# Four residual graph layers: statistics of two units on VectorE, hidden units on ScalarE and GpSimd alone, two partial sums, no loops

## The diff under test

VectorE forms no hidden units. Of every eight groups ScalarE forms 11 units (6 before) and GpSimd 53 (54 before). In three of four pairs VectorE takes the sum of squared deviations of the pair's first two units with one interleaved batch-norm-statistics instruction (256 elements, which are read straight from PSUM), and ScalarE squares 14 units instead of 16. ScalarE goes through the first group's second bank first, then waits for the statistics, then goes on. Two partial sums replace four, which drops the first of two folding steps. All loops are unrolled, and the helper that followed a wait with a semaphore increment is gone.

```diff
+PARTIALS = 2
-CYCLE = 4
-ON_ACT = ((0,), (0,), (0,), ())
-ON_DVE = ((), (1,), (), (0,))
+CYCLE = 8
+ON_ACT = ((0,), (0, 1), (0,), (0,), (0, 1), (0,), (0,), (0, 1))
+PAIR_STATS = (True, True, True, False)
...
+        def paired(k):
+            return PAIR_STATS[(HEAD + k) % CYCLE // 2]
...
+        def stats_before(m):
+            return sum(PAIR_STATS[i % len(PAIR_STATS)] for i in range(m))
...
-                for u in range(len(on_act(k)) + len(on_dve(k)), UG):
+                for u in range(len(on_act(k)), UG):
...
             def act_pair(it, k):
                 more = k + RING < BODY or not isinstance(it, int) or it < ITERS - 1
-                for e in range(2):
-                    for q in range(2):
-                        squares(group_at(it, k + e), k + e, q)
+                squares(group_at(it, k), k, 1, range(QUAD))
+                act.wait_ge(pair_stats, stats_before(group_at(it, k) // 2 + 1))
+                squares(group_at(it, k), k, 0, range(2 * paired(k), QUAD))
+                squares(group_at(it, k + 1), k + 1, 0, range(QUAD))
+                squares(group_at(it, k + 1), k + 1, 1, range(QUAD))
                 if more:
-                    act_hidden(group_at(it, k + RING), k + RING)
+                    act_hidden(group_at(it, k + RING), k + RING, on_act(k + RING)[:1])
                 deviation(it * (BODY // 2) + (HEAD + k) // 2, k)
                 if more:
-                    act_hidden(group_at(it, k + RING + 1), k + RING + 1)
+                    act_hidden(group_at(it, k + RING), k + RING, on_act(k + RING)[1:])
+                    act_hidden(group_at(it, k + RING + 1), k + RING + 1, on_act(k + RING + 1))
...
-            with act.Fori(0, ITERS - 1) as it:
+            for it in range(0, ITERS - 1):
...
+            def unit_pair_stats(g, k):
+                dve.wait_ge(z_ready, 2 * g + 1)
+                nc.vector.bn_stats(VAR[:, slot(k) * UG:slot(k) * UG + 2, :].rearrange("p u w -> p (u w)"),
+                                   PS[:, bank_at(k, 0), 0:2 * P].rearrange("p (u l) -> p l u", u=2)).then_inc(pair_stats, 1)
...
-                        if u % 2 == 0:
-                            dve.wait_ge(summed, g * UG + (i - QUAD + 2))
-                        ins = nc.vector.scalar_tensor_tensor(out=UP[:, h, u, :], in0=z,
-                                                             scalar=W[:, pslot(k), w:w + 1], in1=UP[:, h, u, :],
+                        dve.wait_ge(summed, g * UG + (i - PARTIALS + 1))
+                        ins = nc.vector.scalar_tensor_tensor(out=part, in0=z, scalar=W[:, pslot(k), w:w + 1], in1=part,
                                                              op0=ALU.mult, op1=ALU.add)
...
             def pair(it, k):
...
                 if later:
-                    sums(before, k - 1, 1, (0, 1))
+                    sums(before, k - 1, 1, (0,))
                 inverse(m, k)
                 if later:
-                    sums(before, k - 1, 1, (2,))
+                    sums(before, k - 1, 1, (1, 2))
                 weights(m, k)
                 if later:
                     sums(before, k - 1, 1, (3,))
                 dve.wait_ge(weight_ready, m + 1)
                 sums(g, k, 0)
-                if later and first_unit(k) == 0:
-                    fold(before, k - 1)
-                if k + 1 + RING < BODY or not isinstance(it, int) or it < ITERS - 1:
-                    hidden(group_at(it, k + 1 + RING), k + 1 + RING)
                 sums(g, k, 1)
+                if (k + 2 < BODY or it < ITERS - 1) and paired(k + 2):
+                    unit_pair_stats(group_at(it, k + 2), k + 2)
                 if later and first_unit(k) == 0:
                     keep_u(before, k - 1)
                 sums(group_at(it, k + 1), k + 1, 0)
```

More of the change, by code:

```diff
@@ L95, in gnn_stack @@
         GAMR = sb("GAMR", [P, P])
-        RAMP = sb("RAMP", [P, P // (CYCLE * UG), 3]); SENT = sb("SENT", [P, 1])
+        RAMP = sb("RAMP", [P, GPG + 2 * 3]); SENT = sb("SENT", [P, 1])
         DIAGE = sb("DIAGE", [P, P])
@@ L125, in gnn_stack @@
         JUNK = sb("JUNK", [P, BANKS // 2, QUAD, P], BF16)
-        UP = share(RINGS + SLOTS * CW, GRING * QUAD * P).rearrange("p (h u l) -> p h u l", h=GRING, u=QUAD)
+        UP = share(RINGS + SLOTS * CW, GRING * PARTIALS * P).rearrange("p (h u l) -> p h u l", h=GRING, u=PARTIALS)
         AROWS = sb("AROWS", [P, GRING, QUAD * P], BF16)
         PBS = sb("PBS", [P, GRING, P]); NAS = sb("NAS", [P, GRING, P]); ADJS = sb("ADJS", [P, GRING, P])
-        VAR = sb("VAR", [P, RING, UG]); STD = sb("STD", [P, 2, 2 * UG])
+        VAR = sb("VAR", [P, RING * UG, 3]); STD = sb("STD", [P, 2, 2 * UG])
         RSTD = sb("RSTD", [P, 2, 2 * UG]); W = sb("W", [P, 2, 2 * UG])
-        FOLD = sb("FOLD", [P, 2, P])
         PS = ctx.enter_context(nc.psum_tensor("PS", [P, 8, 512], F32))
@@ L148, in all_steps @@
                 step(0, q)
-            with eng.Fori(1, ROUNDS) as r:
+            for r in range(1, ROUNDS):
                 for q in range(SLOTS):
@@ L173, in on_act, with formed @@
             return ON_ACT[(HEAD + k) % CYCLE]
[L175 to L181, removed]
+        def paired(k):
+            return PAIR_STATS[(HEAD + k) % CYCLE // 2]
+        def formed(g):
+            return sum(len(ON_ACT[i % CYCLE]) for i in range(g + 1))
+        def stats_before(m):
+            return sum(PAIR_STATS[i % len(PAIR_STATS)] for i in range(m))
         def gslot(k):
@@ L198, in cols4 @@
             return t[:, bass.ds(n * NB, NB)].rearrange("p (b o) -> p b o", o=1).broadcast_to([P, NB, P])
-        weights_in = sem("weights_in"); passed = sem("passed")
+        weights_in = sem("weights_in")
         const_step = sem("const_step"); pool_const = sem("pool_const"); ident_ready = sem("ident_ready")
@@ L225, in gnn_stack @@
         staged = [sem(f"staged{b}") for b in range(GRING)]
-        hid_ready = sem("hid_ready"); pool_hid = sem("pool_hid"); act_hid = sem("act_hid"); z_ready = sem("z_ready")
+        pair_stats = sem("pair_stats"); pool_hid = sem("pool_hid"); act_hid = sem("act_hid"); z_ready = sem("z_ready")
         squared = sem("squared"); std_ready = sem("std_ready"); rstd_ready = sem("rstd_ready")
-        weight_ready = sem("weight_ready"); summed = sem("summed"); folded = sem("folded"); u_kept = sem("u_kept")
+        weight_ready = sem("weight_ready"); summed = sem("summed"); u_kept = sem("u_kept")
         deg_ready = sem("deg_ready"); deg_root = sem("deg_root"); dinv_ready = sem("dinv_ready")
@@ L239, in gnn_stack @@
         WEIGHT_LOADS = 17
-        def wait_apart(eng, semaphore, count):
-            eng.wait_ge(semaphore, count)
-            eng.sem_inc(passed, 1)
         block = ctx.enter_context(nc.Block())
@@ L278, in _ @@
                 sp.sem_inc(a_stored[c], 16)
-            with sp.Fori(1, ROUNDS) as r:
+            for r in range(1, ROUNDS):
                 for c in range(SLOTS):
@@ L310, in next_graph @@
             def next_graph(b, h):
-                wait_apart(sp, summed, b * P - (GRING - 1) * P)
+                sp.wait_ge(summed, b * P - (GRING - 1) * P)
                 load_graph(b, h)
                 load_rows(b, h)
-            with sp.Fori(1, GRAPHS // GRING) as t:
+            for t in range(1, GRAPHS // GRING):
                 for h in range(GRING):
@@ L348, in _ @@
             pool.wait_ge(const_step, 3)
-            nc.gpsimd.affine_select(out=RAMP[:], in_=RAMP[:], compare_op=ALU.not_equal, fill=0.0, base=0,
-                                    pattern=[[-CYCLE * UG, P // (CYCLE * UG)], [-UG, 3]],
+            nc.gpsimd.affine_select(out=RAMP[:, 0:GPG], in_=RAMP[:, 0:GPG], compare_op=ALU.not_equal, fill=0.0, base=0,
+                                    pattern=[[-UG, GPG]], channel_multiplier=1).then_inc(pool_const, 1)
+            nc.gpsimd.affine_select(out=RAMP[:, GPG:], in_=RAMP[:, GPG:], compare_op=ALU.not_equal, fill=0.0,
+                                    base=-(UG + 1), pattern=[[-CYCLE * UG, 2], [-3 * UG, 3]],
                                     channel_multiplier=1).then_inc(pool_const, 1)
@@ L371, in beta_term @@
             def beta_term(n, c, k):
-                wait_apart(pool, ln[1].h, n + 1)
+                pool.wait_ge(ln[1].h, n + 1)
                 nc.gpsimd.tensor_tensor(T1[c][:], rows4(BETAR), cols4(S, n), ALU.mult).then_inc(beta_prod, 1)
             def beta_add(n, c, k):
-                wait_apart(pool, beta_prod, n + 1)
+                pool.wait_ge(beta_prod, n + 1)
                 nc.gpsimd.tensor_tensor(chunk(X, n), chunk(X, n), T1[c][:], ALU.add).then_inc(beta_added, 1)
@@ L393, in pool_hidden @@
                 if first_unit(k) == 0:
-                    wait_apart(pool, staged[gslot(k)], turn(g, k) * 48 + 48)
-                for u in range(len(on_act(k)) + len(on_dve(k)), UG):
+                    pool.wait_ge(staged[gslot(k)], turn(g, k) * 48 + 48)
+                for u in range(len(on_act(k)), UG):
                     j = first_unit(k) + u
@@ L401, in pool_pair @@
```

(92 more changed lines are left out.)

## The program it belongs to

```python
h = relu(layernorm(x)); x = x + relu(adj @ (h @ W) + b)        # layer 0
h = relu(layernorm(x))                                         # layer 1
hi = h @ W1[:128]; hj = h @ W1[128:]
hid = relu(hi[:, :, None, :] + hj[:, None, :, :] + b1)         # [64, 128, 128, 128]
y = layernorm(hid @ W2 + b2) * gamma + beta                    # over the last axis
x = x + einsum('bij,bijh->bih', adj, y)
...                                                            # layers 2 and 3: one or two products a graph
```

## Baseline

| What | Value |
|---|---|
| profiled execution, its own time | 2897.08 us |
| its span in the profile | 2895.4 us |
| TensorE busy | 2654.5 us (92%) |
| VectorE busy | 2640.5 us (91%) |
| ScalarE busy | 2656.7 us (92%) |
| GpSimd busy | 2569.3 us (89%) |
| granted TensorE clock, mean | 0.965 |

### One profiled run, no edit

One profiled execution on the slowest core, in us unless ns is written; L12 is line 12 of the kernel. 1 busy time (PEld: TensorE's weight loads), 2 busy tenths in 40 slices (PEclk: granted clock), 3 DMA queues, 4 the chain that ended last, 5 costly groups with the idle time before them and its releaser, 6 DMA issues.

```text
span 2895.4 us, 90432 instructions
## 1 busy us (share of the span) xinstructions
PE 2654.5 (92%) x19809; PEld 2370.3 (82%) x19809; DVE 2640.5 (91%) x10717; ACT 2656.7 (92%) x18147; POOL 2569.3 (89%) x7022
## 2 busy tenths in 40 slices
PE   5789999999999999999999999999999999999978
PEld 4578888888888888888888888888888888888867
DVE  6869899999989989999998998999899899899988
ACT  6889999999999999999999999999999999999956
POOL 3599999999999999999999999999999999999732
PEclk9999999999999999999999999999999999999979
DMA  3310000000000000000000000000000000000012
GB/s 98 102 29 10 11 10 11 7 10 11 10 11 7 10 11 10 11 7 10 11 10 10 8 11 11 10 9 9 10 11 10 7 11 11 11 10 21 2 34 69
DMA packets 96483, 49.98 MB, mean 17 GB/s; under 512 B 30673, under 2 KB 95825, under 8 KB 95825
## 3 DMA queue, kind: packets, MB, share of 16 engines
q1 hardware_dynamic: 95824, 42.83, 5.4%
HBM read 23.93 MB, written 10.49 MB: 12 GB/s over the span
## 4 chain that ended last, share of the span: by engine, by line
POOL 62%; PE 12%; issue 9%; ACT 9%; DVE 6%; DMA 1%; SPq 0%; ACTq 0%; POOLq 0%; DVEq 0%
POOL ARENA L397 62%; ACT JUNK L523 6%; PE PS L914 6%; DVE ARENA L704 4%; PE PS L839 3%; PE PS L905 1%; ACT ARENA L450 1%; DMA ARENA<-in_adj 1%; ACT ARENA L509 1%; PE PS L950 1%; PE PS L875 0%; POOL ARENA L364 0%; PE PS L874 0%; DVE RSTD L685 0%; SPq L274 0%
## 5 line engine op out<-in xcount | busy, mean ns | idle before, releaser
L397 POOL TENSOR_SCALAR ARENA<-NAS,PBS 128x128 f32<-128x128 f32 x6912 | 2451.4, 377 | 116.6 <-PE PS L914 116.6
L523 ACT ACTIVATE JUNK<-PS 128x128 bf16<-128x128 f32 x8192 | 2187.3, 453 | 134.1 <-PE PS L914 134.1
L704 DVE SCALAR_TENSOR_TENSOR ARENA<-PS,W,ARENA 128x128 f32<-128x128 f32 x7936 | 2148.1, 332 | 43.1 <-issue 43.0
L523 ACT ACTIVATION_READ_ACCUMULATOR JUNK<-PS 128x1 f32 x8192 | 2133.3, 386 | 0.0
L914 PE MATMUL PS<-NW2C,ARENA 128*128 128x128 f32 x14848 | 2023.3, 278 | 0.0
L914 PEld LDWEIGHTS PS<-NW2C,ARENA 128*128 128x128 f32 x14848 | 1951.7, 195 | 50.2
L905 PE MATMUL PS<-AROWS,SEL 128*128 128x512 bf16 x2048 | 796.3, 389 | 95.6 <-DVE ARENA L704 84.3
L509 ACT ACTIVATE ARENA<-NAS,PBS 128x128 f32<-128x128 f32 x768 | 450.2, 600 | 0.4 <-POOL ARENA L368 0.4
L914 PE MATMUL PS<-W2C,ARENA 128*128 128x128 f32 x1536 | 321.5, 292 | 56.8 <-issue 48.2
L914 PEld LDWEIGHTS PS<-W2C,ARENA 128*128 128x128 f32 x1536 | 255.2, 192 | 139.9 <-issue 99.5
L905 PEld LDWEIGHTS PS<-AROWS,SEL 128*128 128x128 bf16 x2048 | 199.3, 97 | 200.1 <-DVE ARENA L704 158.4
(11 more groups left out here) (86 smaller groups left out, 863.4 us busy)
## 6 DMA issues: line engine op xcount, KB each, us to landing
ARENA<-in_adj SPq DMA_DIRECT2D x32, 256.0 KB, 3.6
a_scratch<-ARENA SPq DMA_DIRECT2D x16, 384.0 KB, 3.5
AROWS<-a_scratch SPq DMA_DIRECT2D x64, 96.0 KB, 2.0
X<-in_x SPq DMA_DIRECT2D x16, 256.0 KB, 3.7
PBS<-PB SPq DMA_DIRECT2D x64, 64.0 KB, 1.8
NAS<-NA SPq DMA_DIRECT2D x64, 64.0 KB, 2.1
ADJS<-in_adj SPq DMA_DIRECT2D x64, 64.0 KB, 1.9
out_x<-X SPq DMA_DIRECT2D x16, 256.0 KB, 2.4
```

Of the source, the lines that this page charges most:

```text
L397: ins = nc.gpsimd.tensor_scalar(HID[:, slot(k), u, :], NAS[:, gslot(k), :], PBS[:, gslot(k), j:j + 1], -BIG, ALU.min, ALU.max)
L523: ins = nc.scalar.activation(JUNK[:, b % (BANKS // 2), u, :], PS[:, b, u * P:u * P + P], ACT.Square, accum_out=VAR[:, slot(k), i:i + 1])
L704: ins = nc.vector.scalar_tensor_tensor(out=UP[:, h, u, :], in0=z, scalar=W[:, pslot(k), w:w + 1], in1=UP[:, h, u, :], op0=ALU.mult, op1=AL ...
```

## Expected

A ScalarE-VectorE cycle was taken to bound: 3 x 7.25 + 5.05 = 26.8 us per four pairs instead of 20.1, about 860 us over 128 cycles, less 20 to 50 us given back: 3720 us, range 3570 to 3830 us.

## Timing with the edit

The kernel now needs 22.6% more time.

The kernel became slower: 3557.59 us (median of four runs, 3554.55 to 3559.54) against 2901.75 us measured beside it (2899.64 to 2904.84). The ratio is 1.2258, with a 95% interval of 1.2237 to 1.2279, so the change costs 656 us.

A forecast was written before the change was run, and what follows sets the result against it.

The forecast's parts named there:

- The cycle, and slower by far: Pair stage: ScalarE waits early for statistics VectorE takes late, adding about 860 us; slower by over 0.2%, chance 0.93.
- The size of a turn: Pair with statistics, from ScalarE's deviation to its next deviation through VectorE's statistics: 7.25 us.
- From the deviation's start to the inverse's: First stretch of a pair with statistics, from ScalarE's deviation to VectorE's inverse: 0.60 us.
- From the inverse to the end of the statistics: VectorE's eleven sums 2.94 us, inverse and weights 0.30, statistics 0.41, a signal 0.1: 3.75 us.
- Ten squares and a hidden unit: ScalarE's work after the wait: ten squares at 0.25 us and one hidden unit of 0.40 us: 2.90 us.
- The fourth pair: The one pair in four without statistics has no such wait and stays at about 5.05 us.
- A gain of 20 to 50 us from unrolled loops and the shorter end of a graph: Unrolled loops and the shorter chain at graph ends may give back 20 to 50 us.
- GpSimd's 45 us off the path: GpSimd loses 128 of 6912 units, worth 45 us if nothing else bound; forecast to be off the path.
- The strongest way to the other side: Statistics come early enough that ScalarE never waits, saving GpSimd's 45 us: about 2855 us; faster by over 0.2%, chance 0.05.

## Looking back

### Why the prediction was right in kind and 162 us too high

The main cause: the change closes a cycle between ScalarE and VectorE. VectorE takes the statistics of the next pair only after its present pair's inverse and the eleven sums behind it; that inverse cannot start before ScalarE's deviation; and ScalarE waits for the statistics after four squares, with ten more still to do before the next deviation. So the two engines stand in line instead of side by side, for 6.69 us in three pairs of four, where a pair took 5.02 us before. The profile shows 742.5 us of ScalarE's squares waiting for the statistics. That this is the cause is shown by one change: with ScalarE taking the first bank last, so that it waits after twelve squares and not after four, and nothing else altered, the kernel took 2835.2 us instead of 3557.6.

Point by point:

- **The cycle, and slower by far.** Right. Moving the statistics ahead of four of the eleven sums took 391 us off (3166.9 us), 1.0 us for each of 384 pairs with statistics; and leaving the statistics out but keeping a wait at the same place, for the sums behind which they stood, left the kernel at 3619.2 us, against 2936.8 us without that wait. So it is the place of the wait in the two orders, not the statistics instruction. The Trainium skill, page "PSUM — Partial Sum Buffer", section "Engine vs sequencer instructions", says that the queues of ScalarE and VectorE are strictly first in, first out. The trace agrees: ScalarE stood for 2.18 us at this wait, with squares of other banks behind it that did not need the statistics.
- **The size of a turn: 7.25 us forecast, 6.68 us measured.** This is the step that failed, and it is one of size: all three terms of the sum were too large, together by 0.57 us, over 384 pairs 219 us too much.
  - From the deviation's start to the inverse's, 0.60 us was taken and 0.40 is measured. The stretch it was read from was no measure of it, since VectorE's ten sums ran there from 1501.49 for 2.67 us, to 1504.16, just when the inverse started. But the figure itself was true of the kernel before: one pair earlier VectorE stood idle for the deviation, and the distance is 0.60 us too. It became shorter in two steps, which the kernel without statistics and without their wait separates, because its ScalarE does not pause: there it is 0.49 us (rows below the list). So 0.11 us went with the rest of the change; the loops and the helper behind the wait are among what is gone, but no run separates them. The other 0.09 us went where ScalarE pauses in each turn: the deviation's record takes 0.46 us in its unbroken run and 0.37 us here, behind a pause and ten squares.
  - From the inverse to the end of the statistics, with the signal to ScalarE, 3.75 us was forecast and 3.43 + 0.04 measured. Eleven sums took 2.76 us, not 2.94: they start 0.258 us apart, and the 0.267 forecast was the 2.67 us of ten sums divided by ten, which counts the end of the last one, where the next overlaps it. Inverse and weights took 0.25 us, not 0.30. The signal took 0.04 us; the 0.1 put for it stood on no row. The statistics were right, 0.42 us for 0.41.
  - Ten squares and a hidden unit were 2.81 us, not 2.90. The hidden unit is all of it: 0.29 us behind a pause, where 0.40 had been read from an unbroken run.
- **The fourth pair: 5.05 us forecast, 5.20 measured.** 128 x 0.15 = 19 us too little. ScalarE sets this pair: sixteen squares of 0.25 us, three hidden units of about 0.30 and the deviation make 5.12 us from deviation to deviation, and the inverse, behind sixteen squares, follows 0.08 us later than in the pair before.
- **A gain of 20 to 50 us from unrolled loops and the shorter end of a graph.** No row stood behind it, and where it was looked for nearly none of it appears: outside the pair stage the kernel took 2901.75 - 2568 = 334 us before (GpSimd's row, its waits included, gives the stage 2568 us) and 3557.59 - 3235 = 323 us after (128 times four pairs in 25.27 us). Inside the stage the 0.11 us between deviation and inverse are 42 us over 384 pairs; whether the loops made them is open. The forecast took 40 us off for this gain, which hid part of the miss above: without it, it would have been 3761 us, 203 us too high.
- **GpSimd's 45 us off the path.** Right: GpSimd's part of the chain fell from 62% to 0%, and it waited 878 us for TensorE, which waited for VectorE. TensorE's mean granted clock, 0.938 after and 0.965 before, is no cause either: TensorE holds 4% of the chain and waited 671 us for VectorE, and with the statistics four sums earlier the clock was 0.994 while the kernel still took 3166.9 us.
- **The strongest way to the other side: ScalarE never waits for the statistics, about 2855 us.** It did not happen in this kernel. The kernel with the first bank last comes close to it: it took 2835 us, 56 us less than the kernel before beside it, where 45 less had been put. That the sizes are near is luck, for the 45 us were GpSimd's lighter load, and GpSimd holds 0% of that kernel's chain, VectorE's own work 59%. The gain was within reach, and the order of ScalarE's squares threw away about 720 us.

The rows behind the distance from deviation to inverse, of the kernel before (0.60 us) and of the one without statistics and without their wait (0.49 us):

```profile
1498.94 0.45 ACT L515 ACTIVATE STD<-VAR,EPSC 128x16 f32<-128x16 f32 x1
1499.54 0.25 DVE L685 RECIPROCAL RSTD<-STD 128x16 f32<-128x16 f32 x1 [0.29 <-ACT STD L515]
...
1506.63 0.46 ACT L512 ACTIVATE STD<-VAR,EPSC 128x16 f32<-128x16 f32 x1
1507.12 0.25 DVE L682 RECIPROCAL RSTD<-STD 128x16 f32<-128x16 f32 x1 [0.81 <-ACT STD L512]
```

Why ScalarE waits ahead of the first bank at all, instead of only ahead of the deviation: the two engines read the same PSUM bank. The Trainium skill, page "PSUM — Partial Sum Buffer", section "PSUM bank collisions raise a hardware error", says that two engines must not access one bank in the same quadrant of partitions at once, reads included. No run here shows it, because every kernel keeps the two reads apart. Here the cheap way was to come to the shared bank last: ScalarE's squares then stood idle for 41.9 us instead of 771.8.

### What to carry to other kernels

Before one engine hands a piece of work to another, write down the turn: from the point where engine A releases B, through all that stands ahead of the piece in B's order, back to A's wait, and on to A's next release. If that sum is longer than the work of the fullest engine, the gain in work is lost, however small the piece; here a piece of 0.42 us, badly placed, made each pair that has it 1.67 us longer. The cure is in the order: take the result late in the waiting engine's order or make it early in the other's. For the sum use distances from start to start, and read them where the engine has paused as it will pause in the new order: ScalarE's hidden unit and deviation, which took 0.40 and 0.49 us in an unbroken run, took 0.29 and 0.40 us where ScalarE had waited in the same turn.

### What the runs showed that was not expected

The batch-norm statistics over 256 elements, read in an interleaved way straight from PSUM, took 421 ns, about as long as the plain addition of 256 elements in SBUF took before (0.41 us), and the sums after it started 0.34 us behind it; it replaces two squares of 0.25 us on ScalarE. In an unbroken run the records of ScalarE's squares lengthen one by one (over the ten squares behind the wait from 0.28 to 0.34 us) while their starts stay 0.25 us apart; why is not shown. Without the statistics and without the wait the kernel took 2936.8 us, with them in the better order 2835.2 us, so this use of the instruction pays although VectorE is then the fullest part of the chain (59%).
